# Layer norm at the beginning of the next turn's Y phase, and self scores by a product in head form and a selector matmul

**Trace summary.** One profiled execution on the slowest core, in us unless ns is written; L12 is line 12 of the kernel. 1 busy time (PEld: TensorE's weight loads), 2 busy tenths in 40 slices (PEclk: granted clock), 3 DMA queues, 4 the chain that ended last, 5 costly groups with the idle time before them and its releaser, 6 DMA issues. The chain is left out here.

```text
span 571.2 us, 11204 instructions
## 1 busy us (share of the span) xinstructions
PE 488.2 (85%) x3413; PEld 321.9 (56%) x3413; DVE 410.3 (72%) x1173; ACT 266.4 (47%) x490; POOL 180.2 (32%) x161
## 2 busy tenths in 40 slices
PE   8699778869799979998999979997999798857885
PEld 5445456555566647664666556655666456525442
DVE  3394766778568974889299938995689859568843
ACT  1205514717481647445653656274815462450430
POOL 2001301307414561438133923274144612000202
PEclk9959988999999999999999999999999989898999
DMA  6410324141403250415040422134032400340120
GB/s 195 113 39 3 89 59 113 43 118 47 114 18 97 65 157 0 111 43 161 20 111 20 139 65 66 47 110 112 15 98 71 115 3 1 75 113 2 40 37 19
DMA packets 48980, 40.89 MB, mean 72 GB/s; under 512 B 9487, under 2 KB 48952, under 8 KB 48952
## 3 DMA queue, kind: packets, MB, share of 16 engines
q1 hardware_dynamic: 47272, 39.36, 25.1%
q10 hardware_dynamic: 1680, 1.18, 0.8%
HBM read 12.72 MB, written 2.10 MB: 26 GB/s over the span
## 5 line engine op out<-in xcount | busy, mean ns | idle before, releaser
L922 ACT ACTIVATE weights<-ps_exp 128x512 f32<-128x512 f32 x256 | 143.8, 597 | 85.3 <-PE ps_exp L664 76.0
L1083 DVE CUSTOM_DVE_ANT_0 ps_max<-ps_max,max_bias 128x256 f32<-128x256 f32 x256 | 100.4, 456 | 71.3 <-PE ps_max L651 71.2
L1334 POOL TENSOR_TENSOR weights<-weights,key_w 128x512 f32<-128x512 f32 x60 | 89.8, 1517 | 54.0 <-ACT weights L922 54.0
L664 PE MATMUL ps_exp<-q_stack,k_stack 100*128 100x256 bf16 x512 | 94.4, 275 | 10.5 <-DMA q_stack<-maxT 8.4
L651 PE MATMUL ps_max<-k_stack,q_stack 97*128 97x256 bf16 x512 | 92.7, 285 | 12.2 <-DMA q_stack<-parts 5.6
L1076 DVE TENSOR_REDUCE rowmax<-ps_max 128x2 f32<-128x512 f32 x128 | 81.1, 680 | 12.3 <-PE ps_max L651 12.3
L684 PE MATMUL ps_sum<-weights,vals 128*32 128x256 f32 x1024 | 67.9, 388 | 8.5 <-ACT sums L927 4.3
L664 PEld LDWEIGHTS ps_exp<-q_stack,k_stack 100*128 100x128 bf16 x512 | 48.4, 99 | 40.7 <-issue 11.5
L651 PEld LDWEIGHTS ps_max<-k_stack,q_stack 97*128 97x128 bf16 x512 | 45.5, 100 | 44.0 <-DVE rowmax L1076 13.6
L662 PE MATMUL ps_exp<-unlistedT,gate_exp 128*128 128x512 bf16 x128 | 50.0, 390 | 14.3 <-ACT weights L922 7.8
L1114 DVE TENSOR_TENSOR weights<-weights,key_w 128x512 f32<-128x512 f32 x68 | 56.2, 858 | 1.8 <-ACT weights L922 1.8
(11 more groups left out here) (143 smaller groups left out, 709.2 us busy)
## 6 DMA issues: line engine op xcount, KB each, us to landing
q_stack<-parts SPq DMA_DIRECT2D x96, 128.0 KB, 2.4
k_stack<-parts SPq DMA_DIRECT2D x90, 128.0 KB, 2.4
f_in<-in_fside_BxSxS SPq DMA_DIRECT2D x8, 256.0 KB, 4.0
x_in<-in_x SPq DMA_DIRECT2D x8, 256.0 KB, 4.1
wc<-in_L_cond_W SPq DMA_DIRECT2D x8, 256.0 KB, 2.6
out<-x SPq DMA_DIRECT2D x8, 256.0 KB, 2.2
w<-in_w_all SPq DMA_DIRECT2D x2, 512.0 KB, 3.9
w<-in_w_all SPq DMA_DIRECT2D x1, 1024.0 KB, 7.1
```

The costliest lines, as they stand in the source:

```text
L664: last = mm(dst[:, k * S:(k + 1) * S], k_rows[0:ROWS_EXP, at, k * P:(k + 1) * P], q_rows[0:ROWS_EXP, at, :], start=not layer, stop=(not la ...
L922: op(weights[:, e % RING, :], ps_exp[:, e % 2, :], ACT.Exp).then_inc(exp_done, 1)
L1083: last = v.tensor_tensor_reduce(scores, scores, max_bias[:, k, :], 1.0, MAX_START, ALU.add, ALU.max, rowmax[1][:, k, slot(e):slot(e) + 1])
L1334: g.tensor_tensor(wt, wt, key_w[:], ALU.mult).then_inc(weighted_pool, 1)
```

**Starting point.**

| what | value |
|---|---|
| three runs | 575.84, 576.58, 577.46 us |
| profiled execution, its own time | 572.96 us |
| its span | 571.2 us |
| granted TensorE clock, mean | 0.971 |
| busy: TensorE | 488.2 us (85%) |
| busy: VectorE | 410.3 us (72%) |
| busy: ScalarE | 266.4 us (47%) |
| busy: GpSimd | 180.2 us (32%) |

**Reference program.**

```python
# block 0: attention of seq2 over seq1, and each token also over itself
query = seq2 + b_self
q = query @ Wq + bq ; k = cat(seq1 + b_prev, seq2 + b_self) @ Wk + bk
v = cat(seq1, seq2) @ Wv + bv
score_prev = q @ k[:l1].T * SCALE            # keys past seq_len masked
score_self = (q * k[l1:]).sum(-1) * SCALE    # one number for a token and head
weights = softmax(cat(score_prev, score_self))
x = x + (weights[..., :-1] @ v[:l1] + weights[..., -1:] * v[l1:]) @ Wo + bo
# block 1: attention of x on itself, dense with a bias or over 32 listed keys, by batch
x = x + attention(x) @ Wo.T + bo
# block 2: a dense layer chosen by category
x = x + x @ W[cat] + b[cat]
# block 3: an adapter chosen by language, then a layer norm, gamma and beta
h = relu(x @ W1 + b1)
y = x + h @ W2 + b2
x = x + (y - mean(y)) * rsqrt(var(y) + 1e-5) * gamma + beta
```

**Change tried.** The layer norm of a batch is made at steps 1 to 3 of the next turn's Y (for the last batch at the end, as before); the store of its result and the loads of the next batch's block 2 and 3 weights go behind it on the queue's engine. The self keys are projected with the features on the partitions; one VectorE operation for each half adds their bias and multiplies by the queries, which lie in that form already, and TensorE sums the 16 features of a head by a matmul with a 0/1 selector (`of_head`) of 8 columns. The self keys' bias comes from small matmuls at the start in place of a row product. The loop is turns 3 to 6, with turn 2 written out. All step tables are drawn up anew; of those, the rows of the steady Y phase, `SPLIT_MAX` and `STEP_OF` are shown.

```diff
-         "Y": {"l0_fT": 0, "l1_unfold1": 7, "l0_q": 2, "l0_xT": 0, "l1_out": 12, "l0_k": 4, "l0_unfold0": 12,
-               "l0_unfold1": 14, "l1_unfold0": 6, "l3_x": 16, "l1_attnT": 10, "l0_attnT": 15, "l1_v": 19,
-               "l2_out": 14, "l3_adapt": 23, "l0_self_k": 25, "l3_hidden": 17, "l1_maxT": 23, "l0_self_qT": 25},
...
+         "Y": {"l0_fT": 0, "l1_out": 13, "l1_unfold1": 7, "l0_q": 2, "l0_k": 4, "l0_xT": 0, "l0_unfold0": 13,
+               "l0_unfold1": 14, "l3_x": 16, "l1_attnT": 11, "l0_attnT": 15, "l1_unfold0": 6, "l1_v": 20,
+               "l0_self_k": 25, "l3_hidden": 16, "l2_out": 14, "l3_adapt": 20, "l0_self_qT": 25, "l1_maxT": 24},
...
-         "Y": {"l0_fT": 0, "l0_xT": 2, "l0_q": 4, "l0_k": 4, "l1_unfold0": 7, "l1_unfold1": 7, "l0_unfold0": 13,
-               "l1_out": 12, "l0_unfold1": 14, "l1_attnT": 10, "l2_out": 14, "l0_attnT": 16, "l3_hidden": 18,
-               "l3_x": 17, "l1_v": 23, "l3_adapt": 23, "l1_maxT": 24, "l0_self_k": 25, "l0_self_qT": 25},
...
+         "Y": {"l0_fT": 1, "l0_xT": 2, "l0_q": 3, "l0_k": 4, "l1_unfold0": 6, "l1_unfold1": 7, "l0_unfold0": 14,
+               "l1_out": 13, "l0_unfold1": 14, "l1_attnT": 11, "l2_out": 14, "l0_attnT": 15, "l3_hidden": 19,
+               "l3_x": 18, "l1_v": 22, "l3_adapt": 20, "l1_maxT": 24, "l0_self_k": 25, "l0_self_qT": 25},
...
-SPLIT_MAX = {"X": 13, "Y": 18, "X1": 13, "Y8": 23}
-STEP_OF = {"dense_w": 8, "key_w": 9, "x_bo": 7, "max_bias": 20, "self_wv": 25, "self_w": 21, "layer_norm": 23,
-           "ln_end": 25, "self_w1": 22, "x_bo1": 2, "self_wv1": 24, "max_bias1": 20, "max_bias8": 23, "dense_w8": 11,
-           "key_w8": 9, "layer_norm8": 23, "layer_norm9": 24}
...
+SPLIT_MAX = {"X": 14, "Y": 19, "X1": 18, "Y8": 17}
+STEP_OF = {"dense_w": 6, "key_w": 9, "x_bo": 8, "max_bias": 19, "self_wv": 20, "self_w": 24, "norm": 1,
+           "norm_end": 3, "layer_norm": 24, "ln_end": 25, "self_w1": 24, "x_bo1": 5, "self_wv1": 20, "max_bias1": 24,
+           "max_bias8": 15, "dense_w8": 11, "key_w8": 9, "layer_norm8": 24, "layer_norm9": 21}
...
-STEADY = (2, B - 2)
+STEADY = (3, B - 2)
...
+                if t.runs("l0_proj"):
+
+                    wait(sp, part_hi[0], t.count(lambda i: i + 1))
+                    load_tokens(i + 1)
+                if t.runs("l0_rest"):
+                    if t.fixed and t.i == B:
+                        wait(sp, exp_scored, scored_before(EXP_PARTS, B, "X"))
+                        load_row(k_stack[0], MASK_ROW, zero).then_inc(row_cleared, 16)
+                    elif t.runs("l1_exp"):
+                        wait(sp, exp_scored, t.count(lambda i: scored_before(EXP_PARTS, i, "X") + H))
+                    load_stacks(t, 1, 1)
+                if t.runs("norm"):
                     wait(sp, y_ready, t.count(lambda i: i - 2))
+                    sp.dma_start(tokens(out, i - 3), x4[:]).then_inc(out_stored, 16)
+                if t.runs("l1_rest"):
...
-                if t.runs("l0_proj"):
-
-                    wait(sp, part_hi[0], t.count(lambda i: i + 1))
-                    load_tokens(i + 1)
-                if t.runs("l0_rest"):
-                    if t.fixed and t.i == B:
-                        wait(sp, exp_scored, scored_before(EXP_PARTS, B, "X"))
-                        load_row(k_stack[0], MASK_ROW, zero).then_inc(row_cleared, 16)
-                    elif t.runs("l1_exp"):
-                        wait(sp, exp_scored, t.count(lambda i: scored_before(EXP_PARTS, i, "X") + H))
-                    load_stacks(t, 1, 1)
 
                 if t.runs("l0_proj"):
                     wait(sp, exp_scored, t.count(lambda i: scored_before(EXP_PARTS, i, "Y") + H))
                     load_mask(i + 1)
                     load_stacks(t, 0, -1)
-                if t.runs("l1_rest"):
-                    wait(sp, y_ready, t.count(lambda i: i - 1))
+                if t.fixed and t.i == B + 1:
+                    sp.wait_ge(y_ready, B)
                     sp.dma_start(tokens(out, i - 2), x4[:]).then_inc(out_stored, 16)
...
-                through(setup_bank["b_heads"][:, ND:2 * ND], w0["k"], COL["prev"]).then_inc(setup_filled, 1)
...
-            def setup_keys():
-
-                pe.wait_ge(bcast_ready, 1)
-                pe.wait_ge(row_loaded, 16)
-                for c in range(ND):
-                    mm(setup_bank["b_row"], self_bcast[:, c, :], w0["k"][:, c, :], start=(c == 0), stop=False)
-                mm(setup_bank["b_row"], ones[:, :], row[:, :], start=False, stop=True).then_inc(setup_filled, 1)
+                through(setup_bank["b_heads"][:, ND:2 * ND], w0["k"], COL["prev"])
+                through(setup_bank["b_heads"][:, 2 * ND:3 * ND], w0["k"], COL["self"]).then_inc(setup_filled, 1)
 
             def setup_rest():
...
-                elif name in ("l0_self_k", "l0_self_v"):
-                    last = to_tokens(dst, fT, w0[name[-1]])
+                elif name == "l0_self_v":
+                    last = to_tokens(dst, fT, w0["v"])
+                elif name == "l0_self_k":
+                    last = to_heads(dst, w0["k"], fT)
                 elif name == "l0_self_qT":
-                    after("l0_q")
-                    last = to_token_rows(dst, qk[0][:, 0, :].rearrange("p (c s) -> p c s", c=ND))
+                    wait_copied(pe, t, "l0_self_k")
+                    for k in range(NT):
+                        for blk in range(ND):
+                            n = (k * ND + blk) * HB
+                            last = mm(dst[:, n:n + HB], self_qk[:, blk, k * P:(k + 1) * P], of_head[:], start=True, stop=True)
...
-                ps = setup_bank["b_heads"].rearrange("p (w b) -> p w b", w=2)
+                ps = setup_bank["b_heads"].rearrange("p (w b) -> p w b", w=3)
                 v.tensor_tensor(b_heads[:, 0, 1, :], ps[:, 1, :], cols[:, COL["k0"], :], ALU.add)
+                v.tensor_tensor(b_self[:], ps[:, 2, :], cols[:, COL["k0"], :], ALU.add)
                 link(v.tensor_tensor(b_heads[:, 0, 0, :], ps[:, 0, :], cols[:, COL["q0"], :], ALU.add))
                 v.tensor_scalar(b_heads[:, 0, 0, :], b_heads[:, 0, 0, :], SCALE, None, ALU.mult).then_inc(setup_taken, 1)
-                v.tensor_copy(self_bcast[:], cols[:, COL["self"], :].unsqueeze(2).to_broadcast([P, ND, P])).then_inc(bcast_ready, 1)
-
-            def key_bias():
+                v.tensor_reduce(of_head[:], ident[:].rearrange("p (d h) -> p h d", h=HB), AX.X, ALU.add)
+
+            def output_biases():
                 dve.wait_ge(setup_filled, 2)
-                v.tensor_copy(b_selfrow[:], setup_bank["b_row"]).then_inc(setup_taken, 1)
-
-            def output_biases():
-                dve.wait_ge(setup_filled, 3)
...
                 if layer == 0:
-                    wait(dve, self_score_ready, b(1))
+                    before = bank_of("l0_self_qT", (t.i if t.fixed else STEADY[0]) - 1)
+                    wait(dve, emptied[before], t.count(lambda i: fills_before("l0_self_qT", i - 1) + 1))
...
                     if t.fixed and t.i == -1:
-                        key_bias()
-                        dve.wait_ge(setup_taken, 2)
+                        dve.wait_ge(setup_taken, 1)
+                    wait_copied(dve, t, "l0_q")
                     wait_filled(dve, t, name)
-                    v.tensor_tensor(self_k[:], ps.rearrange("p (t d) -> p t d", t=NT),
-                                    b_selfrow[:].unsqueeze(1).to_broadcast([P, NT, D]), ALU.add).then_inc(done, 1)
+                    for blk in range(ND):
+                        last = v.scalar_tensor_tensor(self_qk[:, blk, :], ps[:, blk * S:(blk + 1) * S], b_self[:, blk:blk + 1],
+                                                      qk[0][:, 0, blk * S:(blk + 1) * S], ALU.add, ALU.mult)
+                    last.then_inc(done, 1)
                 elif name == "l0_self_qT":
 
-                    wait_copied(dve, t, "l0_self_k")
                     wait_filled(dve, t, name)
-                    v.tensor_tensor(flat(self_qk[:]), ps, flat(self_k[:]), ALU.mult).then_inc(done, 1)
-                    wait_copied(dve, t, name)
-                    for k in range(NT):
-                        last = v.tensor_reduce(by_head(self_score[:, k, :]),
-                                               self_qk[:, k, :].rearrange("p (b d h) -> p b h d", b=ND, d=DH), AX.X, ALU.add)
-                    last.then_inc(self_score_ready, 1)
+                    v.tensor_copy(self_score[:].rearrange("p t (h b) -> p t b h", b=ND),
+                                  ps[:, 0:NT * H].rearrange("p (t b h) -> p t b h", t=NT, b=ND)).then_inc(done, 1)
...
-            def layer_norm(t):
-                wait_copied(dve, t, "l3_adapt")
+            def layer_norm(t, at):
+                bank_then = bank_of("l3_adapt", (t.i if t.fixed else STEADY[0]) - at)
+                wait(dve, emptied[bank_then], t.count(lambda i: fills_before("l3_adapt", i - at) + 1))
+                n = t.count(lambda i: i - 1 - at)
+                if not t.fixed:
```

(85 more changed lines are left out.)

**Estimate beforehand.** TensorE was taken to bound the kernel. Terms of -0.5 - 0.15 + 0.5 - 0.6 = -0.75 us over seven turns, -5 us, and about -0.5 us for setup gave 576.6 - 5.5 = 571 us, range 563 to 580.

**Effect.** Slower: a run takes 1.3% more time than it did.

| | before | after |
|---|---|---|
| median | 576.21 us (574.78 to 577.46, 4 runs) | 581.74 us (579.83 to 584.87, 4 runs) |
| ratio after/before | | 1.0129, 95% interval 1.0075 to 1.0182 |
| span of the profiled execution | 571.2 us | 579.5 us |
| its own time | 572.96 us | 581.62 us |
| granted TensorE clock, mean | 0.971 | 0.949 |

A forecast was written before the change was run, and what follows sets the result against it.

The forecast's parts named there:

- TensorE bounds the kernel: Steady turn: TensorE busy about 50 of 55 us, so the change pays by what it takes from the remaining 5 us.
- Less VectorE work: Self scores, each batch: VectorE loses operations of 2.6 us in all and gets 1.2 us in all.
- Four narrow matmuls in 0.45 us: Self scores on TensorE: four transposes of 0.60 us become four narrow matmuls near 0.45 us, -0.15 us a turn.
- A new wait of 1.1 us: Selector matmuls behind the self keys' projection wait for VectorE's product; some 0.4 us hidden, 0.5 us lost a turn.
- The moved layer norm gives 0.5 us a turn: Layer norm goes from Y's end to its beginning; VectorE reaches X's first row maxima about 4 us earlier, TensorE gains 0.5.
- The new tables give 0.6 us a turn: Adapter product, step 23 to 20, goes ahead of the maxima's transpose waiting 1.5 us; with freed VectorE, 0.6 us a turn.
- The shorter setup gives 0.5 us: Kernel's start: a shorter setup takes about 0.5 us off the whole time, once.
- The way to the other side, about 582 us: VectorE busy elsewhere, selector wait 2 us in each of seven turns, new tables bring nothing; chance of slower by over 0.3%: 0.24.

**Why the prediction was wrong.**

The main cause of the measured loss is the self score's new form. It puts a hand-over from TensorE to VectorE and back at the end of every turn, where TensorE had gone straight on: from block 1's maxima transpose to the next exponential (the boundary) it takes 5.04 us instead of 3.75. The clearest evidence is a pair of kernels with the old step tables and the moved layer norm, which differ in the form alone: 583.25 us with the new form and 574.14 us with the old one (ratios to the kernel before 1.0132 and 0.9960). The changed kernel with the old form put back had a ratio of 1.0060 in place of 1.0129. The second cause is the last turn, whose weights are asked for behind the moved layer norm: with the layer norm of the last batch but one put back, the end of the kernel became 4.0 us shorter in the trace (42.5 to 38.5), and the ratio fell to 1.0083, a fall that by itself is within the noise. With both undone the ratio was 0.9997, clear of the changed kernel's.

The forecast was 571 us, from a sum of -0.75 us a turn, against 581.74 us measured. A chain of four kernels shows where the sum went wrong. The kernel before has a steady turn of 60.7 us; with the layer norm moved alone, 60.1 (ratio 0.9960); with the new form besides, 61.2 (1.0132); with the new tables too, which is the changed kernel, 61.7 (1.0129). So the three parts gave -0.6, +1.1 and +0.5 us a turn in the middle of the kernel, where the forecast had -0.5, +0.35 (0.5 less 0.15) and -0.6. Step by step:

- *TensorE bounds the kernel, being busy 50 of the 55 us of a turn, and VectorE's time counts only where TensorE waits for it.* The turn is 60.7 us, with TensorE busy for 55.2 (242.56 to 303.22 us of the trace before); the idle part, 5.5 us, was read nearly right. The conclusion held: VectorE's busy time fell from 410.3 to 393.8 us and the kernel became slower. Busy shares do not show the loss, as TensorE's is 85% in both kernels. The Trainium skill warns of this share: in "Trainium Kernel Development and Optimization", section "Performance Expectations", matmul busy time is called a bad metric of how close a kernel is to its roofline. This case's trace fits that, with the same 85% at spans of 571.2 and 579.5 us.
- *Less VectorE work: 1.4 us a batch.* Right in size (two fused operations in 0.88 us and a copy of 0.19 us in place of 2.6 us), and worth nothing here, since VectorE then idles for 2.09 and 1.15 us around them.
- *Four narrow matmuls in 0.45 us, where the transposes took 0.60 us, a gain of 0.15 us.* This is the step that failed most clearly. They took 1.06 us of busy time, and 0.91 us until the next matmul could start against 0.44 us for the transposes: a loss of 0.47 us. The narrow side did not help. The trace shows them as eight matmul records with eight weight loads of 128 columns, against four of each for the transposes, and each record advances TensorE by 0.11 us in both cases, with 8 columns streaming or with 128:

```profile
248.00 0.97 PEld L760 LDWEIGHTS ps_work<-of_head,self_qk 128*128 128x128 f32 x8 [1.37 <-DVE self_qk L1156]
```

```profile
245.12 0.57 PEld L581 LDWEIGHTS ps_work<-ident,qk 128*128 128x128 f32 x4
```

  The Trainium skill states in "TensorE: Matmul & The Clock Gate", section "LDWEIGHTS (loading the stationary operand)", that the columns of the stationary operand set the load's time, not the contraction. The trace after agrees: float32 loads took 186 ns with 64 rows and 128 columns, a median of 192 ns with 128 rows and 128 columns, and 136 ns with 128 rows and 64 columns.
- *A new wait of 1.1 us, of which 0.4 us is hidden, 0.5 us lost a turn.* The mechanism was right, and so were the gap, 1.14 us, and roughly the hidden part, 0.32 us (0.54 us from the row maxima to the exponential before, 0.22 after). But 1.1 less 0.4 is 0.7, not 0.5, and 0.82 us were lost. With the matmuls' 0.47 the boundary lost 1.29 us, where the forecast had 0.35: 0.62 us of the miss are the matmuls and 0.32 the wait.
- *The moved layer norm gives 0.5 us a turn.* Right in the undisturbed turns (60.0 to 60.3 us in three of turns 3 to 6), but one took 60.95 us, and over turns 2 to 6 the move gave 1.7 us, 0.3 a turn. Each turn's gain lies in Y: at its beginning TensorE waits 0.6 to 0.8 us for block 0's row of maxima (the 24 KB that bring the transposed maxima to where the exponentials read them) where it had waited 1.4. Part is lost again in X. Nothing now holds back the loads of the next batch's inputs, which start as the row of maxima leaves (242.08 us in that kernel, 258.72 before), and TensorE waits for that row, block 1's, up to 1.2 us.
- *The new tables give 0.6 us a turn, as the adapter product goes ahead of a transpose that waits 1.5 us for VectorE.* This step failed too, on a misread line. The adapter product and block 1's transpose belong to phase Y, and in the kernel before that transpose came right behind the product without a wait. The wait of 1.5 us is at block 0's transpose in phase X, 27.7 us later:

```profile
241.50 1.13 PE L743 MATMUL ps_work<-wa,hidden 64*128 64x256 f32 x4
242.56 0.29 PE L772 MATMUL ps_work<-ident_b,max_parts 128*128 128x128 bf16 x2
270.26 0.28 PE L772 MATMUL ps_work<-ident_b,max_parts 128*128 128x128 bf16 x2 [1.54 <-DVE max_parts L1106]
```

  Under the new tables the wait is gone, but TensorE waits 1.22 us for weighed exponentials in the same half, and the stretch from the first exponential to block 0's transpose stayed at 23.93 us (23.94 before). In Y the wait for block 0's row of maxima is 1.5 us with the new tables, where it is 0.7 us with the old ones and all else the same. Put on the kernel before by themselves, the tables lengthened a steady turn from 60.7 to 61.75 us and gave a ratio of 1.0041.
- *The shorter setup gives 0.5 us.* Not seen. TensorE's first row maxima began at 26.2 to 31.1 us in the four traces with the new form and at 23.9 to 29.0 us in the six with the old one, and in the changed kernel the first selector matmuls waited 3.7 us for VectorE there.
- *Left out: the last turn.* The sum ran over seven turns alike. In the last one VectorE weighs all heads before it reaches the layer norm, the loads start 16.6 us later, and TensorE waits 2.43 us for them and then runs at the lower clock.
- *The way to the other side, about 582 us.* The time came true by luck. It had VectorE busy elsewhere and a wait of 2 us in each of seven turns; VectorE was idle, and the wait in a steady turn was 0.97 us. Its other half, that the new tables bring nothing, held for the time.

The form's cost differs from turn to turn (0.3 to 1.2 us under the old tables, 0.4 to 0.9 under the new ones), and the boundary accounts for it. With the new form the boundary is 5.0 us in every steady turn. With the old form and the moved layer norm it is 3.7 to 4.8 us (in the kernels with the old tables and with the new), as TensorE waits up to 1.2 us for the row of maxima that leaves beside the input loads. Each of turns 3 to 6 is with the old form shorter by what its boundary is shorter, within 0.1 us, but for the one turn that ran partly at the lower clock. The selector's time covers the wait for the row, and so the form looks cheaper where that wait is long.

What stays open is phase X under the new tables. With both causes undone and the input loads held back, the boundary was 3.8 us, and the rest of X took 24.6 us instead of 24.0, so the turn stayed at 61.1. The wait of 1.2 us for weighed exponentials stands in both kernels and cannot be the difference; the second one has a new wait of 0.5 us for VectorE's row maxima, and no run took that away. Open as well is how much of the form's 9.1 us comes from outside the steady turns: 3.4 of the 7.8 us between the traces of that pair lie in turns 2 to 6.

**What to carry to other kernels.**

Before work is shifted from a half idle engine to the one that bounds the kernel, write down the order of hand-overs: a chain A to B to A stops engine A for B's whole time plus the signals, whatever B's busy share is, unless A has other work in its own order just there. Even then another wait can follow: with the selector matmuls moved behind block 0's output product their wait of 0.97 us was gone, but TensorE waited 1.13 us for the row of maxima instead, and the turn was 0.1 us shorter. A narrow matmul whose data stand as the stationary operand cost as much here as one of 128 columns (0.11 us each), so price it by its weight loads. When a wait is to be removed by moving an operation, look first in which phase that wait stands. And when an operation moves over a turn's border, ask what was queued behind it (stores, the next weights, the next inputs), and look at the last turn by itself.

**What the runs showed of the hardware that was not expected.**

- A small DMA on the critical path (24 KB, the row of maxima) was slowed by two loads of 256 KB issued at the same time: with the self scores as before and the last weights in time, the boundary was about 4.4 us with them and 3.8 us with the loads held back, and at one place the wait was 2.01 against 1.05 us.
- An idle gap can cost twice, where the granted clock falls behind it. About 1 us behind the end of a gap of 2.01 us (at 123.93 us) TensorE went to the lower clock, 0.67 in the mean from 125 to 130 us (bf16 matmuls of 512 columns in 0.63 us instead of 0.38), and behind the gap of 2.43 us at the end the same eight float32 matmuls took 3.55 instead of 1.97 us. Behind the wait of 1.05 us in the kernel with its input load held back it stayed at the full 2.4 GHz. A gap is not the whole story: in the changed kernel a stretch at 1.2 GHz from 311.9 to about 315.4 us came 2.2 us behind a wait of 0.97 us, and the same wait stands in every other steady turn, where the clock stayed up.
- A float32 matmul record with 8 streaming columns advanced TensorE as slowly as one of a transpose with 128: eight records of 8 columns in 0.91 us, four of 128 in 0.44 us, and eight of 256 in 1.83 us.
